# Turning the first h1 by TensorE, eight slots at the end, and half of the attention remainders moved to VectorE

## What was changed

It has three parts, and with them the order in all the lists.

1. In the opening, x of batch 0 is loaded in two halves. Both halves of h1 of batch 0 are turned by TensorE in fp32 into PSUM (`turn_h1`, 16 transposes of 128x128), and ACT and DVE split the turned matrix (`hi_h1T`, `lo_h1T`). The DMA transposes and the split by GpSimd of that batch go. Four small loads are issued by SP after adj, no longer by ACT.
2. For batches 6 and 7, p has eight slots; four of them lie in memory that h1 no longer uses.
3. The remainder of p, which GpSimd made for each row tile, is made by GpSimd for even row tiles and by VectorE for odd ones (`lo_p_even`, `lo_p_odd`).

```diff
+            def turn_h1(bb, s, q, k):
+                if k == 0:
+                    pe.wait_ge(consts, 4)
+                for i in range(TK):
+                    pe.wait_ge(h1_made, TK * k + i + 1)
+                    for c in range(CT):
+                        mm = pe.transpose(first_bank(k)[:, (i * CT + c) * P:(i * CT + c + 1) * P],
+                                          h1_rows(s, k)[:, i, c * P:(c + 1) * P], ident[:])
+                mm.then_inc(h1_turned, 1)
+            def hi_h1T(bb, s, q, k):
+                act.wait_ge(h1_turned, k + 1)
+                act.activation(h1T_hi[:, halves(k)].rearrange("p j i -> p (j i)"), first_bank(k), ACT.Copy).then_inc(h1T_hi_made, 1)
+            def lo_h1T(bb, s, q, k):
+                dve.wait_ge(h1T_hi_made, k + 1)
+                dve.tensor_tensor(h1T_lo[:, halves(k)].rearrange("p j i -> p (j i)"), first_bank(k),
+                                  h1T_hi[:, halves(k)].rearrange("p j i -> p (j i)"), ALU.subtract).then_inc(h1T_split, 1)
...
+        def slot_of(s, t):
+            return t if s >= B - 2 else t % RING
...
-            def lo_p(b, s, q, t):
+            def lo_p_even(b, s, q, t):
                 r = t % RING
                 pool.wait_ge(p_hi_made, NT * b + t + 1)
                 pool.tensor_tensor(score[:, r, 0:N // 2].bitcast(F16), score[:, r], p_hi[:, t % 2],
-                                   ALU.subtract).then_inc(p_split, 1)
+                                   ALU.subtract).then_inc(p_split[t % 2], 1)
+            def lo_p_odd(b, s, q, t):
+                r = t % RING
+                dve.wait_ge(p_hi_made, NT * b + t + 1)
+                dve.tensor_tensor(score[:, r, 0:N // 2].bitcast(F16), score[:, r], p_hi[:, t % 2],
+                                   ALU.subtract).then_inc(p_split[t % 2], 1)
```

The list of TensorE in the opening, and that of VectorE at the end (here around `lo_g1(7, 7, 0, 7)`, the last remainder that `attend(7, 7, 0, 0)` needs):

```diff
+            turn_h1(0, 0, 0, 0)
             turn_adj(0, 0, 0, 0)
             turn_adj(0, 0, 0, 1)
+            project_0(0, 0, 0, 0)
+            turn_h1(0, 0, 0, 1)
+            project_0(0, 0, 0, 1)
             turn_adj(0, 0, 0, 2)
             turn_adj(0, 0, 0, 3)
-            turn_adj(0, 0, 0, 4)
-            project_0(0, 0, 0, 0)
-            project_0(0, 0, 0, 1)
-            turn_adj(0, 0, 0, 5)
             project_0(0, 0, 0, 2)
             project_0(0, 0, 0, 3)
+            turn_adj(0, 0, 0, 4)
             mix(0, 0, 0, 0)
+            turn_adj(0, 0, 0, 5)
             mix(0, 0, 0, 1)
...
+            lo_p_odd(7, 7, 0, 1)
+            lo_g1(7, 7, 0, 7)
+            elu_sums(6, 6, 0, 2)
             add_beta(7, 7, 0, 2)
             mask_max(7, 7, 0, 3)
+            invert_sums(7, 7, 0, 0)
             leaky_relu(7, 7, 0, 4)
+            add_beta(7, 7, 0, 3)
             mask_max(7, 7, 0, 4)
-            add_beta(7, 7, 0, 3)
+            elu_sums(6, 6, 0, 3)
             leaky_relu(7, 7, 0, 5)
-            lo_g1(7, 7, 0, 7)
```

More of the change, by code:

```diff
@@ L115, in two_layers @@
         adj_scaled = score
+        spare_hi = [part[:, i * NT:(i + 1) * NT] for part in (h1T_hi, h1T_lo) for i in range(2)]
+        spare_lo = [h1_f32[:].bitcast(F16).rearrange("p t c -> p (t c)").rearrange("p (u j i) -> p u j i", u=2, j=NT)[:, i] for i in range(2)]
+        spare_lo += [part[:].rearrange("p t c -> p (t c)").rearrange("p (j i) -> p j i", j=NT) for part in (h1_hi, h1_lo)]
         hw_ps = ctx.enter_context(nc.psum_tensor("hw_ps", [P, 2, HALF], F32))
@@ L145, in two_layers @@
             sem, ("g1_done", "g1_hi_made", "g1_split", "s_made", "s2_done", "s2_made"))
[L146 to L149, removed]
+        relu_made, leaky, masked, neg_max_made, exp_made, beta_ready, p_made, p_hi_made = map(
+            sem, ("relu_made", "leaky", "masked", "neg_max_made", "exp_made", "beta_ready", "p_made", "p_hi_made"))
+        p_split = [sem(f"p_split_{parity}") for parity in range(2)]
+        pT_hi_landed = [sem(f"pT_hi_landed_{r}") for r in range(2 * RING)]
+        pT_lo_landed = [sem(f"pT_lo_landed_{r}") for r in range(2 * RING)]
         att_done, inv_made = map(sem, ("att_done", "inv_made"))
@@ L173, in of, with slot_hi, slot_lo, landings @@
             return rows[bass.ds(batch, 1)].rearrange("o p t c -> p (o t) c")
-        def landings(b, t):
-            return (b * (NT // RING) + t // RING + 1) * 16
+        def slot_of(s, t):
+            return t if s >= B - 2 else t % RING
+        def slot_hi(r):
+            return pT_hi[:, r] if r < RING else spare_hi[r - RING]
+        def slot_lo(r):
+            return pT_lo[:, r] if r < RING else spare_lo[r - RING]
+        def landings(b, s, t):
+            if s < B - 2:
+                return (b * (NT // RING) + t // RING + 1) * 16
+            return ((B - 2) * (NT // RING) * (t < RING) + b - (B - 2) + 1) * 16
+        def wait_landed(eng, landed, b, s, t):
+            if t < 0:
+                b, s, t = b - 1, s - 1, t + NT
+            if s >= 0:
+                eng.wait_ge(landed[slot_of(s, t)], landings(b, s, t))
         def g0_bank(s, j):
             return hw_ps[:, j - 2] if s == 0 and j >= 2 else mix_ps[:, j % 2]
+        def first_bank(k):
+            return (mix_ps, hw_ps)[k][:].rearrange("p b h -> p (b h)")
         def halves(k):
             return slice(k * TK * CT, (k + 1) * TK * CT)
-        def h1_stage(s, k):
-            return (h2_f32, h2_hi, h2_lo) if s == 0 and k == 1 else (h1_f32, h1_hi, h1_lo)
+        def h1_rows(s, k):
+            return h2_f32 if s == 0 and k == 1 else h1_f32
         def batches(eng, run):
@@ L245, in turn_p_lo @@
             def turn_p_lo(b, s, q, t):
[L246 to L249, removed]
-            def run(b, s, q):
[L252 to L257, removed]
+                r = slot_of(s, t)
@@ new lines, in turn_p_lo @@
+                if s == B - 1:
+                    sp.wait_ge(att_done, NT * (B - 2) + t + 1)
+                elif r < RING:
+                    wait_first(sp, att_done, NT * b + t + 1 - RING)
+                else:
+                    sp.wait_ge(g0_done, PAIRS * B)
+                wait_first(sp, p_split[t % 2], NT // 2 * b + t // 2 + 1)
+                sp.dma_start_transpose(slot_lo(r), score[:, t % RING, 0:N // 2].bitcast(F16)).then_inc(pT_lo_landed[r], 16)
+            def run(b, s, q):
@@ L258, in run @@
                 turn_h1_lo(b + 1, s + 1, q, 1)
                 turn_p_hi(b - 1, s - 1, q, 5)
+                turn_p_lo(b - 1, s - 1, q, 5)
+                load(b + 2, s + 2, q)
                 turn_p_hi(b - 1, s - 1, q, 6)
+                turn_p_lo(b - 1, s - 1, q, 6)
                 store(b - 1, s - 1, q, 0)
-                turn_p_lo(b - 1, s - 1, q, 5)
-                turn_p_lo(b - 1, s - 1, q, 6)
                 turn_p_hi(b - 1, s - 1, q, 7)
+                store(b - 1, s - 1, q, 1)
@@ L274, in run @@
                 store(b - 1, s - 1, q, 2)
+                turn_p_lo(b, s, q, 2)
                 store(b - 1, s - 1, q, 3)
+                turn_p_lo(b, s, q, 3)
                 turn_h2_hi(b + 1, s + 1, q, 0)
-                turn_p_lo(b, s, q, 2)
                 turn_h2_lo(b + 1, s + 1, q, 0)
+                turn_h1_hi(b + 2, s + 2, q, 1)
                 turn_p_hi(b, s, q, 3)
[L280 to L285, removed]
+                turn_p_hi(b, s, q, 4)
+                turn_p_lo(b, s, q, 4)
+                turn_h2_hi(b + 1, s + 1, q, 1)
+                turn_h2_lo(b + 1, s + 1, q, 1)
+            turn_h1_lo(1, 1, 0, 0)
             turn_h1_hi(1, 1, 0, 0)
-            turn_h1_lo(1, 1, 0, 0)
+            turn_h1_hi(1, 1, 0, 1)
+            turn_h2_lo(0, 0, 0, 0)
             turn_h2_hi(0, 0, 0, 0)
-            turn_h2_lo(0, 0, 0, 0)
+            load(2, 2, 0)
             turn_h1_lo(1, 1, 0, 1)
-            load(2, 2, 0)
-            turn_h1_hi(1, 1, 0, 1)
             turn_h2_hi(0, 0, 0, 1)
             turn_h2_lo(0, 0, 0, 1)
+            turn_p_hi(0, 0, 0, 0)
             turn_h1_lo(2, 2, 0, 0)
-            turn_p_hi(0, 0, 0, 0)
-            turn_p_hi(0, 0, 0, 1)
+            turn_h1_hi(2, 2, 0, 0)
             turn_p_lo(0, 0, 0, 0)
             turn_p_lo(0, 0, 0, 1)
+            turn_p_hi(0, 0, 0, 1)
+            turn_p_lo(0, 0, 0, 2)
+            turn_p_hi(0, 0, 0, 2)
             turn_h2_hi(1, 1, 0, 0)
             turn_h2_lo(1, 1, 0, 0)
-            turn_p_lo(0, 0, 0, 2)
-            turn_h1_hi(2, 2, 0, 0)
-            turn_p_hi(0, 0, 0, 2)
             turn_p_hi(0, 0, 0, 3)
             turn_p_lo(0, 0, 0, 3)
-            batches(sp, run)
[L308 to L312, removed]
+            turn_h1_hi(2, 2, 0, 1)
+            turn_p_hi(0, 0, 0, 4)
+            turn_p_lo(0, 0, 0, 4)
+            turn_h2_hi(1, 1, 0, 1)
+            turn_h2_lo(1, 1, 0, 1)
+            batches(sp, run)
             turn_h1_lo(7, 7, 0, 1)
@@ L417, in split_1 @@
             def split_1(bb, s, q, k):
[L418 to L424, removed]
+                wait(pool, h1T_lo_landed[1 - k], 16 * (bb - 1 + k))
+                pool.wait_ge(h1_hi_made, NK * (bb - 1) + k + 1)
```

(136 more changed lines are left out.)

548 lines of the change are left out of this document (254 added, 294 removed).

## The computation

```python
def gcn(x, adj, weight, bias):
    d = where(adj.sum(1) > 0, rsqrt(adj.sum(1)), 0)
    return (adj * d[:, None] * d[None, :]) @ (x @ weight) + bias

def gat(x, W, a, beta, mask):
    h = x @ W
    s1, s2 = h @ a[:F, 0], h @ a[F:, 0]
    e = leaky_relu(s1[:, :, None] + s2[:, None, :], 0.2) * mask
    return elu(softmax(e, axis=2) @ h + beta * h)

h = relu(layernorm(x)); x = x + gcn(h, adj, weight, bias)
h = relu(layernorm(x)); x = x + gat(h, W, a, beta, adj)
```

## Where the time went without the edit

| | before |
|---|---|
| median of 3 runs | 521.39 us (520.5 to 522.49) |
| the profiled execution, its time / its span | 519.41 us / 517.6 us |
| PE busy | 457.5 us (88%) |
| DVE busy | 402.7 us (78%) |
| ACT busy | 410.2 us (79%) |
| POOL busy | 340.8 us (66%) |
| mean granted TensorE clock | 0.973 |
| share of the last chain: PE / DVE / ACT / POOL | 74% / 9% / 6% / 5% |

### Its profile

The page is one execution under the profiler, slowest core; times in us unless marked ns, Lnnn a source line. Parts: engine busy times, 40 slices in busy tenths (PEclk is TensorE's granted clock), DMA queues, the critical chain, the costliest instruction groups (busy, mean ns, idle before and its releaser), DMA issues.

```text
span 517.6 us, 11638 instructions
## 1 busy us (share of the span) xinstructions
PE 457.5 (88%) x4032; PEld 402.3 (78%) x4032; DVE 402.7 (78%) x841; ACT 410.2 (79%) x671; POOL 340.8 (66%) x296
## 2 busy tenths in 40 slices
PE   0389969968999999999899999999999999985395
PEld 0278948847888888887788888888888888874284
DVE  3797437988697879887688979887988688787982
ACT  2744647879898988898788999898989868888863
POOL 2733421696869865986389586977698548855585
PEclk9999989989999999999899999999999999999598
DMA  8911290389949995699569994899588764776594
GB/s 279 325 35 21 46 181 1 71 163 192 160 69 182 194 176 105 147 196 179 96 90 177 209 172 62 173 214 161 91 172 131 118 147 93 144 135 126 106 176 124
DMA packets 221897, 72.99 MB, mean 141 GB/s; under 512 B 203664, under 2 KB 220688, under 8 KB 221840
## 3 DMA queue, kind: packets, MB, share of 16 engines
q1 hardware_dynamic: 220864, 71.33, 71.1%
q10 hardware_dynamic: 976, 0.92, 0.6%
HBM read 13.50 MB, written 8.39 MB: 42 GB/s over the span
## 4 chain that ended last, share of the span: by engine, by line
PE 74%; DVE 9%; ACT 6%; POOL 5%; issue 3%; DMA 2%; POOLq 0%; SPq 0%; ACTq 0%; DVEq 0%
PE mix_ps L892 13%; PE mix_ps L894 13%; PE mix_ps L893 13%; PE tr_ps L975 8%; PE tr_ps L979 8%; PE tr_ps L976 8%; PE hw_ps L892 3%; PE hw_ps L894 3%; PE hw_ps L893 3%; DMA adj_rows<-in_adj 2%; DVE score L1198 2%; PE tr_ps L964 2%; POOL score L443 1%; DVE elu_neg L1224 1%; DVE score L1203 1%
## 5 line engine op out<-in xcount | busy, mean ns | idle before, releaser
L443 POOL TENSOR_TENSOR score<-score,p_hi 128x1024 f16<-128x1024 f32 x64 | 143.5, 2243 | 63.5 <-ACT p_hi L659 63.3
L893 PE MATMUL mix_ps<-g_lo,adjT_hi 128*128 128x256 f16 x512 | 139.6, 273 | 0.0
L892 PE MATMUL mix_ps<-g_hi,adjT_hi 128*128 128x256 f16 x512 | 139.6, 273 | 0.0
L894 PE MATMUL mix_ps<-g_hi,adjT_lo 128*128 128x256 f16 x512 | 139.6, 273 | 0.0
L975 PE MATMUL tr_ps<-g_hi,pT_hi 128*128 128x256 f16 x512 | 117.6, 276 | 13.8 <-DVE g_lo L1188 10.8
L976 PE MATMUL tr_ps<-g_lo,pT_hi 128*128 128x256 f16 x512 | 117.5, 276 | 0.0
L1203 DVE CUSTOM_DVE_ANT_0 score<-score,adj_rows 128x1024 f32<-128x1024 f32 x64 | 99.8, 1560 | 1.0 <-DVE score L1198 0.7
L1198 DVE SCALAR_TENSOR_TENSOR score<-tr_ps,s_col,score 128x1024 f32<-128x1024 f32 x64 | 81.1, 1277 | 11.9 <-ACT score L644 11.7
L649 ACT ACTIVATE score<-score,neg_max 128x1024 f32<-128x1024 f32 x64 | 73.2, 1144 | 12.1 <-DVE neg_max L1206 11.0
L659 ACT ACTIVATE p_hi<-score 128x1024 f16<-128x1024 f32 x64 | 66.8, 1051 | 18.3 <-DVE score L1213 18.3
L644 ACT ACTIVATE score<-s_rows,s_col 128x1024 f32<-128x1024 f32 x64 | 71.6, 1140 | 3.6 <-issue 1.5
(11 more groups left out here) (92 smaller groups left out, 886.0 us busy)
## 6 DMA issues: line engine op xcount, KB each, us to landing
xin<-in_x SPq DMA_DIRECT2D x8, 1024.0 KB, 6.0
out_x<-xmid SPq DMA_DIRECT2D x32, 256.0 KB, 2.4
adj_rows<-in_adj SPq DMA_DIRECT2D x4, 1024.0 KB, 14.4
pT_hi<-p_hi SPq DMA_TRANSPOSE x64, 3.3
pT_lo<-score SPq DMA_TRANSPOSE x64, 3.3
pT_hi<-in_L_gnn_weight ACTq DMA_DIRECT2D x1, 256.0 KB, 5.2
pT_hi<-in_L_gnn_W ACTq DMA_DIRECT2D x1, 256.0 KB, 9.1
pT_hi<-in_L_gnn_a ACTq DMA_DIRECT2D x1, 256.0 KB, 11.1
```

The lines of the kernel that those rows point to most:

```text
L443: pool.tensor_tensor(score[:, r, 0:N // 2].bitcast(F16), score[:, r], p_hi[:, t % 2], ALU.subtract).then_inc(p_split, 1)
L892: pe.matmul(dst, left[0], right[0], start=first, stop=False)
L893: pe.matmul(dst, left[0], right[1], start=False, stop=False)
L894: return pe.matmul(dst, left[1], right[0], start=False, stop=last)
```

## Timing with the edit

The kernel now needs 1.0% more time.

The changed kernel takes 525.62 us (median of 6 runs, 523.79 to 528.12), the kernel before 520.56 us (6 runs). The ratio is 1.0101 with a 95% interval of 1.0068 to 1.0134: slower by 1%, where 513 us was forecast. The profiled execution took 525.53 us, its span is 523.7 us.

What follows compares the result with a forecast made beforehand. The prediction took TensorE to bound the steady part, with idle time to win in the opening and at the end. Sum: 521.4 - 4 (opening) + 1 (steady) - 4 (end) = 514, leaned to 513 us; range 503 to 521 us.

Steps and rivals of the forecast that it cites:

- Steady part: Batches: 32 remainders moved to VectorE cost it 39 us, about 5 per batch; TensorE stays the bound, perhaps 1 us of stalls.
- 61 of 64.7 us: Steady stretch from 323.50 us: VectorE's forecast busy time, up from 54.83 us, less what GpSimd's lighter load may give back.
- The rival named in the prediction: Batches and end: VectorE becomes the bound, its added 39 us show in part; 527 us; slower by over 0.5%: chance 0.12.
- about 25 us of slack: In the 527 us case: VectorE's slack, taken off its 39 us of added passes.
- Opening: Between 13 and 26 us: h1 turns and two projections fill TensorE's idle time, VectorE takes back about 1 us; gain 4 us.
- End: After the batches: g1's remainder comes earlier, but VectorE gets some five more passes, 6 us; gain about 4 us, not 10.
- TensorE's 10.8 us wait: At the end, before the attend that waits for the last remainder of g1; part of the 10.8 us was to go.

## Review

### Why the prediction was wrong

**The main cause.** Two of the three parts act against each other. The new opening alone makes the kernel 510.9 us, 10.2 us faster than the 521.1 us of the kernel before, measured beside it. The remainders of p that VectorE took over cost more than that. With the moved pass shortened in its place from 1.36 to 0.485 us (a fill with zeros; the odd remainders left out), nothing else touched, the changed kernel went from 525.6 to 515.0 us: 10.7 us hang on the 32 subtractions that VectorE makes. And with only the opening and the move, all else in the old order, the kernel went from 510.9 to 539.1 us. The remaining 515.0 - 510.9 = 4.1 us belong to the new order, the waits and fills that stay in VectorE's list, and the eight slots together. The eight slots alone changed nothing (510.1 us); the rest was not told apart.

By stretch, from one profiled execution of each kernel (us). The cuts are ScalarE's copy of s2 out of PSUM, which each kernel makes once in each batch; period 3 holds the jump back of the loop, and periods 2, 5 and 6 are plain steady ones.

| stretch | before | opening alone | move added, old order | full change | full change, pass shortened |
|---|---|---|---|---|---|
| start to the first copy | 83.5 | 73.7 | 74.2 | 73.5 | 73.9 |
| period 1 | 53.6 | 53.6 | 53.9 | 50.5 | 50.1 |
| period 2 | 54.3 | 54.3 | 58.6 | 56.6 | 55.3 |
| periods 3 and 4 | 112.8 | 114.3 | 122.6 | 122.5 | 117.3 |
| periods 5 and 6 | 108.7 | 108.7 | 115.7 | 113.0 | 111.0 |
| period 7 | 52.2 | 52.2 | 57.8 | 57.8 | 58.4 |
| last copy to the end | 52.5 | 52.8 | 54.4 | 49.8 | 48.6 |

Against the opening alone, the full change lost 14.8 us in periods 2 to 6, and the shortened pass gives 8.5 us of that back, and nothing in period 7. So the larger part of the loss of the middle goes with what the moved passes do; that of period 7 in the full change has another cause, which is open.

**Steady part: "TensorE stays the bound, with perhaps 1 us of new stalls". This is the step that failed.** The load was forecast well: 39 us added to VectorE were expected, 43.6 us came. A pass took 1.36 us, not 1.21: the price was read from a pass with an operand in PSUM, and the moved pass has both in SBUF, which a GpSimd instruction can stretch (the last section). And 10.4 us came back from shorter `mask_max` and elu passes. It was wrong to read room off the busy share. VectorE was to stand at 61 of 64.7 us, and that seemed to leave TensorE full. In the trace it stands at 51.2 of 56.5 us, and TensorE, which had been busy 54.30 of 54.30 us, is idle 1.8 us in a plain period. These are its waits there, from 303.1 to 359.6 us:

```profile
PE hw_ps L901 <- DVE g_lo L1224: 1.1, 1, 1.1
PE tr_ps L984 <- DVE s_col L1229: 0.7, 1, 0.7
```

and this is all of them with the pass shortened, from 296.6 to 351.9 us:

```profile
PE tr_ps L984 <- DVE s_col L1228: 0.7, 1, 0.7
```

The wait of 1.1 us for a remainder of g1 goes with the length of the moved passes. The 0.7 us for the last score columns stays. It is there too when GpSimd makes all remainders in the new order, so it belongs to the order; before the change neither wait is there. VectorE works through one list in order, and the piece that TensorE waits for came at 349.11 us, at the end of 6.4 us without a gap: a `mask_max` of 3.02 us, an `add_beta` of 1.64 us (both beside GpSimd instructions; their shortest are 1.21 and 0.33 us) and a `leaky_relu` of 1.27 us stood in front. The moved pass stands directly behind. So a moved pass need not stand in front of the late piece; by which pieces its length reaches that one was not shown. The seven periods lost 18.8 us: about 2.2 us in a plain steady one, 5.6 us in the last, 9.7 us in the two around the back edge of the loop, less 3.1 us won in the first. With the move alone in the old order of all lists the plain period was 57.9 us, 3.6 us more than before, so the new order is not needed for the loss.

In the last period the longest wait of TensorE is 4.1 us, for the DMA transpose of the remainder of h2. With the pass shortened that period was no shorter (58.4 us), so its 5.6 us do not hang on the length of the moved passes.

The rival named in the prediction, VectorE becoming the bound in the batches at 527 us, came near in time, at 525.6 us, and had the right parts against each other. It had been given a chance of 0.12. Its mechanism is only in part what happened: VectorE was not full (51.2 of 56.5 us). And the prediction took about 25 us of slack off the 39 us, a figure that no row or run shows. That 527 came out near is in part luck, since the opening was worth 10.2 us and not the 4 in the forecast.

**The back edge.** Period 3 holds TensorE's jump back to the start of the loop body. Before, TensorE stood 2.0 us there with nothing that the profile shows to wait for. After, by the list of TensorE's instructions (start us, us, what, idle before):

```profile
231.92 0.40 PE L901 MATMUL hw_ps<-w_hi,h2T_hi 128*128 128x259 f16 x1 [3.75 <-issue]
```

and by stretches of 2 us (stretch, length; busy us and instructions of PE, PEld, DVE, ACT, POOL; clock; DMA share; GB/s):

```profile
228.00:230.00 2.00, 0.17 (x2) 0.00 (x0) 1.97 (x5) 1.55 (x4) 0.00 (x0) 1.00 1.11 85
230.00:232.00 2.00, 0.08 (x1) 0.09 (x2) 0.11 (x1) 0.00 (x0) 0.00 (x0) 0.78 0.78 163
232.00:234.00 2.00, 2.00 (x10) 1.41 (x11) 0.09 (x1) 0.51 (x2) 0.00 (x0) 0.50 1.24 108
234.00:236.00 2.00, 2.00 (x12) 1.40 (x10) 1.67 (x5) 2.00 (x4) 0.82 (x1) 0.50 0.74 149
236.00:238.00 2.00, 2.00 (x11) 1.45 (x10) 0.00 (x0) 0.13 (x2) 0.46 (x1) 0.51 1.06 345
238.00:240.00 2.00, 2.00 (x20) 1.77 (x19) 0.42 (x1) 0.70 (x3) 0.00 (x0) 1.00 0.28 97
```

TensorE is idle for 3.75 us, the granted clock then stands at 0.50 (1.2 of 2.4 GHz) for some 6 us, and 10 to 12 matmuls run in 2 us instead of 20. Meanwhile ScalarE and VectorE stand still, waiting for the projections (3.95 and 3.80 us). Periods 3 and 4 together lost 9.7 us, 5.3 us more than two plain ones. The prediction had nothing on the edge. Not all of this is the order's: with the opening alone, where the lists at the edge are those of before, TensorE already stood 3.8 us and the period was 2.0 us longer; with the eight slots added to that kernel, which changes only batches 6 and 7, it stood 2.0 us again. So the stall differs between kernels with the same lists at the edge, and why is open. With the pass shortened, TensorE stood 2.8 us and periods 3 and 4 took 117.3 instead of 122.5 us.

**Opening: "Gain: 4 us". Right in kind, mis-sized.** It measured 10.0 us in the traces and 10.2 us when the opening was tried alone. The 16 new transposes were priced well, at 3.9 us (they took 3.4), and they do stand in idle time. TensorE's first work starts at 12.5 us, not 15.7 us, its waits up to the first copy of s2 fall from 29.5 to 21.1 us, and between 13 and 26 us it is busy 10.55 us where it had been busy 3.91. The forecast moved 5 us of projections and stopped there. The waits between later adjacency tiles (5.7 us before, 2.4 us after) and the weights' remainder were left out. So was TensorE's own work: up to that copy it fell from 53.95 to 52.32 us with the new transposes in it, since the 64 transposes of the adjacency tiles took 8.9 us instead of 12.7. The weights' remainder takes VectorE 0.68 us now and had taken 2.65 us, when it ran beside a GpSimd subtraction (of 2.13 us, from 15.93 us on).

**End: "the end gains about 4 us". Wrong.** From the last copy of s2 on it gained 2.7 us, but period 7 before it lost 5.6 us. TensorE's 10.8 us wait did go, and nothing came of it: with the opening alone, then that one piece moved earlier and all else kept, the other waits, for the weights p and for the elu passes, grew from 3.0 to 11.7 us, and the stretch from the last copy to the end went from 52.8 to 52.5 us. Eight slots alone left it at 52.9 us. The 2.7 us that the full change gained there, and the 3.9 us with the pass shortened, were not traced to a piece. By the chain, the end is paced by the score chain of the last batch. The chain of work that ended last in the kernel after (start us, us, what) is nearly all VectorE there:

```profile
497.10 1.14 DVE score L1239
...
498.76 1.18 DVE score L1234
...
500.20 1.14 DVE score L1239
...
501.63 2.78 DVE score L1219
504.41 1.20 DVE score L1234
...
505.87 1.13 DVE score L1239
```

L1219 is the moved remainder. From 470 us on it stands in this chain four times, with 6.55 us in all, once with 2.78 us, a pass that met GpSimd.

### What to carry to other kernels

Idle time of an engine in a pipeline that another engine bounds is not room: a pass put into an in-order list moves what stands behind it, and here 5 us more in a batch, on an engine with 9 us of idle time, made the period 2.2 to 3.6 us longer. So ask for each added pass what stands behind it and how late that already comes. When a change has several parts, price them as separate kernels: here one part was worth 10 us and another took all of it back, and a third was worth nothing. A long wait of the bounding engine at the end is worth nothing if the chain that feeds the next one ends no earlier.

### What the runs showed of the hardware

VectorE passes with both operands in SBUF can stretch when they meet a GpSimd instruction, and those with one in PSUM did not. In the kernel before, the instructions of three lines (duration ns min/median/max, first and last start):

```profile
L1203 DVE CUSTOM_DVE_ANT_0 score<-score,adj_rows x64: 1198/1222/3152, 88.1 to 499.1; 128x1024 f32<-128x1024 f32 x64
...
L1224 DVE SCALAR_TENSOR_TENSOR elu_neg<-elu_neg,elu_pos x32: 679/685/2352, 128.8 to 513.0; 128x512 f32<-128x512 f32 x32
...
L1198 DVE SCALAR_TENSOR_TENSOR score<-tr_ps,s_col,score x64: 1265/1276/1285, 85.7 to 497.8; 128x1024 f32<-128x1024 f32 x64
```

The third reads tr_ps in PSUM and never leaves 1.265 to 1.285 us, though most of its passes run beside a GpSimd instruction. The first two are mostly near their minimum, and go up to 2.6 and 3.5 times that. Of the first, the 15 passes that met no GpSimd instruction took 1.20 to 1.23 us, and each of the 23 over 1.4 us had met one. The moved remainder is of their kind (1.190 to 2.783 us in the kernel after), so a pass taken from GpSimd still collides with what GpSimd keeps. How much is lost depends on what falls on what: with the odd remainders back on GpSimd in the new order, `mask_max` rose to 1.973 us in the mean, from 1.482 us, and the kernel took 555.4 us. The Trainium skill, page "GPSIMD Engine Reference", section "Specifications", says that GpSimd's SBUF interfaces are shared with VectorE and names contention with VectorE instructions that have two SBUF inputs; these three rows agree.

At the loop's back edge TensorE stood idle for 2.0 us in one kernel and 3.75 us in another, and after the latter ran some 6 us at half the granted clock, shown above.
